# Expert tiles of a mixture-of-experts layer: weights as the stationary operand, and two weighted adds into DRAM under way

### What does this kernel compute?

```python
top_logits, top_indices = jax.lax.top_k(x @ router_w, 2)
scores = jax.nn.softmax(top_logits, axis=-1)
# every token goes to its two experts e:
g, u = jnp.split(x @ w1[e], 2, axis=-1)        # w1[e]: 256 x 1024, g and u: 512 wide
y_e = (jax.nn.silu(g) * u) @ w2[e]             # w2[e]: 512 x 256
combined = scores[0] * y_e0 + scores[1] * y_e1
shared = (jax.nn.silu(x @ w_gate) * (x @ w_up)) @ w_down
out = combined + shared
```

### What does the change do?

The blocks of `w1` (128 x 128) become stationary and the 128 transposed rows move, so gate and up come out with the inner dimension on the partitions, as the down product wants it. A tile has 48 products of 128 columns there, where it had 12 of 512. The transposes of the activation are gone: ScalarE and VectorE split it into f16 halves from SBUF. The down product of tile j-1 is done in the slot of tile j, and the transposes of the rows stand between gate and up. The adds count on two semaphores, even and odd tiles. An add waits for the one two tiles earlier, and for its neighbour before it only where the two tiles have different experts (`fence`); rows that pad a tile are added to four spare blocks of `shared_d` instead of one.

```diff
     t32["region"] = np.broadcast_to(REGION * np.arange(EXPERTS), (P, EXPERTS))
     t32["upto"] = np.broadcast_to(np.tri(EXPERTS).reshape(1, -1), (P, EXPERTS * EXPERTS))
     t32["mhalf"] = np.full((P, HEADS), -0.5)
+    t32["fence"] = np.broadcast_to(16 * ((np.arange(TILES + 1) + 1) // 2), (P, TILES + 1))
     t32["iotat"] = np.broadcast_to(np.arange(TILES + 1), (P, TILES + 1))
     t16 = {"ident": np.eye(P), "before": np.triu(np.ones((P, P)), 1), "ones": np.ones((P, P))}
     empty = np.zeros((META, 4), np.int32)
     empty[:, 0] = np.arange(META) % P
-    empty[:, 2] = TOKENS + np.arange(META) % P
+    empty[:, 2] = TOKENS + np.arange(META) % (2 * P)
+    empty[SPARE:, 2] += 2 * P
     return (np.concatenate([np.asarray(t32[n], f) for n, _ in _F32], 1),
             np.concatenate([np.asarray(t16[n], np.float16) for n, _ in _F16], 1), empty)
...
     rows_d = nc.dram_tensor("rows_d", (TOKENS, D), F32, kind="Internal").ap()
     res_d = nc.dram_tensor("res_d", (TOKENS, D), F32, kind="Internal").ap()
-    shared_d = nc.dram_tensor("shared_d", (TOKENS + P, D), F32, kind="Internal").ap()
+    shared_d = nc.dram_tensor("shared_d", (TOKENS + 4 * P, D), F32, kind="Internal").ap()
     meta_d = nc.dram_tensor("meta_d", (META, 4), I32, kind="Internal").ap()
     xf = x.rearrange("b n d -> (b n) d")
     outf = out.rearrange("b n d -> (b n) d")
...
                     slot(m * 4 + i, i, m)
             for j in range(TILES // 4 * 4, TILES + 2):
                 slot(j, j % 4, j // 4)
+
+        def half_of(j, i, m):
+
+            return j // 2 if isinstance(j, int) else m * 2 + i // 2
 
         def has(j, shift):
...
             for c in range(2, CPS):
                 load_x(0, c)
             sp.dma_start(meta_d, empty).then_inc(meta_empty, 16)
-            sp.dma_start(shared_d[TOKENS:, :], xf[0:P, :]).then_inc(meta_empty, 16)
+            sp.dma_start(shared_d[TOKENS:, :], xf[0:4 * P, :]).then_inc(meta_empty, 16)
             for i, w in enumerate((w_gate, w_up)):
                 sp.dma_start(rawGU[:, :, i * SHARED:(i + 1) * SHARED], w.rearrange(row, p=P)).then_inc(set_in[2], 16)
             sp.dma_start(rawDn, w_down.rearrange(row, p=P)).then_inc(set_in[2], 16)
...
                 if has(j, 0):
                     at_j = bass.ds(first_row(j), C)
                     if not isinstance(j, int) or j >= 4:
-                        sp.wait_ge(added, 16 * (j - 3))
+                        sp.wait_ge(added[i % 2], 16 * (half_of(j, i, m) - 1))
                     with nc.allow_non_contiguous_dma(reason="one index a row"):
                         sp.dma_start(sidx[i % 4][:, :], meta_d[at_j, 2:3]).then_inc(sidx_in[i % 4], 16)
                 if isinstance(j, int) and j < SEQS:
...
                     sp.dma_start(cx[:, j * 4:j * 4 + 4, :], res_d[at_g, :].rearrange(four, p=P)).then_inc(known_in, 16)
 
             run_tiles(sp, tile_slot)
-            sp.wait_ge(added, 16 * TILES)
+            for k in range(2):
+                sp.wait_ge(added[k], 16 * ((TILES + 1 - k) // 2))
             for g in range(SEQS):
                 if g >= 4:
                     sp.wait_ge(c_in[g % 4], 16)
...
             rows_T(0, 0, 0)
 
             def tile_slot(j, i, m):
+                def gate_or_up(half, e):
+                    bank = (A0, A1, A2, A3)[2 * (i % 2) + half]
+                    for q in range(INTER // P):
+                        cols = slice(half * INTER + q * P, half * INTER + (q + 1) * P)
+                        last = product(bank[:, q * P:(q + 1) * P], [([w1s[:, bass.ds(e, 1), a, k, cols] for a in range(2)],
+                                                                     [eT[:, i % 2, a, k, :] for a in range(2)]) for k in range(KT)])
+                    last.then_inc(gu_ready, 1)
+
                 if has(j, 0):
                     e = pe.value_load(owner[0:1, bass.ds(j, 1)], min_val=0, max_val=EXPERTS - 1)
                     pe.wait_ge(eT_lo, j + 1)
                     if not isinstance(j, int) or j >= 2:
                         pe.wait_ge(e_act, j - 1)
-                    for half in range(2):
-                        product((A0, A1, A2, A3)[2 * (i % 2) + half][:, :],
-                                [([eT[:, i % 2, a, k, :] for a in range(2)],
-                                  [w1s[:, bass.ds(e, 1), a, k, half * INTER:(half + 1) * INTER] for a in range(2)])
-                                 for k in range(KT)]).then_inc(gu_ready, 1)
+                    gate_or_up(0, e)
                 if has(j, 1):
                     rows_T(j + 1, i + 1, m)
+                if has(j, 0):
+                    gate_or_up(1, e)
                 if has(j, -1):
-                    pe.wait_ge(e_act, j)
-                    if not isinstance(j, int) or j >= 2:
-                        pe.wait_ge(ea_lo, j - 1)
-                    for q in range(INTER // P):
-                        last = nc.tensor.transpose(A4[:, q * P:(q + 1) * P], eg[:, (i - 1) % 2, q * P:(q + 1) * P], ident)
-                    last.then_inc(aT_ready, 1)
-                if has(j, -2):
-                    e = pe.value_load(owner[0:1, bass.ds(j - 2, 1)], min_val=0, max_val=EXPERTS - 1)
-                    pe.wait_ge(ea_lo, j - 1)
-                    if isinstance(j, int) and j == 2:
+                    e = pe.value_load(owner[0:1, bass.ds(j - 1, 1)], min_val=0, max_val=EXPERTS - 1)
+                    pe.wait_ge(ea_lo, j)
+                    if isinstance(j, int) and j == 1:
                         pe.wait_ge(piece_free, UNITS * PIECES)
-                    if not isinstance(j, int) or j >= 4:
-                        pe.wait_ge(res_copied, j - 3)
-                    product(FB[i % 2][:, 0:D], [([eaT[:, i % 2, a, q, :] for a in range(2)],
-                                                 [w2s[:, bass.ds(e, 1), a, q, :] for a in range(2)])
-                                                for q in range(INTER // P)]).then_inc(res_ready, 1)
+                    if not isinstance(j, int) or j >= 3:
+                        pe.wait_ge(res_copied, j - 2)
+                    product(FB[(i - 1) % 2][:, 0:D], [([eaT[:, (i - 1) % 2, a, q, :] for a in range(2)],
+                                                       [w2s[:, bass.ds(e, 1), a, q, :] for a in range(2)])
+                                                      for q in range(INTER // P)]).then_inc(res_ready, 1)
 
             run_tiles(pe, tile_slot)
...
                 if has(j, 0):
                     e = act.value_load(owner[0:1, bass.ds(j, 1)], min_val=0, max_val=EXPERTS - 1)
                     act.wait_ge(gu_ready, 2 * j + 1)
+                    if not isinstance(j, int) or j >= 2:
+                        act.wait_ge(ea_lo, j - 1)
                     nc.scalar.activation(eg[:, i % 2, :], (A0, A2)[i % 2][:, :], ACT.Silu,
                                          scale=exp_scale[:, bass.ds(e, 1), 1:2].rearrange("p a b -> p (a b)")).then_inc(e_silu, 1)
                 if has(j, 1):
                     rows_hi(j + 1, i + 1)
+                if has(j, 0):
+                    act.wait_ge(e_act, j + 1)
+                    if not isinstance(j, int) or j >= 2:
+                        act.wait_ge(res_ready, j - 1)
+                    nc.scalar.activation(eaT[:, i % 2, 0, :, :].rearrange("p q t -> p (q t)"), eg[:, i % 2, :], ACT.Copy).then_inc(ea_hi, 1)
                 if has(j, -1):
-                    act.wait_ge(aT_ready, j)
-                    nc.scalar.activation(eaT[:, (i - 1) % 2, 0, :, :].rearrange("p q t -> p (q t)"), A4[:, :], ACT.Copy).then_inc(ea_hi, 1)
-                if has(j, -2):
-                    act.wait_ge(res_ready, j - 1)
-                    act.wait_ge(weighed, j - 1)
-                    if not isinstance(j, int) or j >= 6:
-                        act.wait_ge(added, 16 * (j - 5))
-                    nc.scalar.activation(res[(i - 2) % 4][:, :], FB[i % 2][:, 0:D], ACT.Copy,
-                                         scale=scale_of[:, bass.ds(j - 2, 1)]).then_inc(res_copied, 1)
+                    act.wait_ge(res_ready, j)
+                    act.wait_ge(weighed, j)
+                    if not isinstance(j, int) or j >= 5:
+                        act.wait_ge(added[(i + 1) % 2], 16 * (half_of(j, i, m) - (1 if i % 2 else 2)))
+                    nc.scalar.activation(res[(i - 1) % 4][:, :], FB[(i - 1) % 2][:, 0:D], ACT.Copy,
+                                         scale=scale_of[:, bass.ds(j - 1, 1)]).then_inc(res_copied, 1)
 
             run_tiles(act, tile_slot)
...
             nc.vector.scalar_tensor_tensor(start[:, :], k32("iotat"), float(P), start_f[:, :], ALU.mult, ALU.add).then_inc(tables_ready, 1)
             while left:
                 piece_left()
-
-
             dve.wait_ge(tables_ready, 2)
+            then(nc.vector.tensor_tensor(same[:, 1:], owner[:, 1:], owner[:, 0:TILES], ALU.is_equal))
+            nc.vector.scalar_tensor_tensor(fence[:, 1:], same[:, 1:], -16.0, k32("fence")[:, 1:], ALU.mult, ALU.add).then_inc(tables_ready, 1)
```

(41 more changed lines are left out.)

### Where does the old version spend its time?

How to read it: one execution, slowest core, us unless ns; L and a number is a source line. 1 busy time by engine, 2 the same in 40 slices (tenths; PEclk the granted TensorE clock), 3 DMA queues, 4 the chain that set the end, 5 groups by cost and what they waited for, 6 DMA issues and landing times. The chain is left out here.

```text
span 1079.3 us, 27523 instructions
## 1 busy us (share of the span) xinstructions
PE 907.0 (84%) x7886; PEld 642.1 (59%) x7887; DVE 683.4 (63%) x1806; ACT 577.8 (54%) x1145; POOL 598.1 (55%) x643
## 2 busy tenths in 40 slices
PE   3468989988988988899899887699999999999800
PEld 1245667766776766666667665366666666666500
DVE  4867688797788787876987875144444444344325
ACT  3545656667666657656666553144444444444314
POOL 2154656757566676756667455235555555555437
PEclk9678999999999999999999998799999999999955
DMA  8011212212222212222122110354333333333354
GB/s 279 20 54 55 87 47 75 90 50 84 68 73 74 78 63 68 63 63 78 54 73 89 41 61 21 98 124 74 54 59 59 57 56 55 57 57 55 41 158 173
DMA packets 84533, 80.55 MB, mean 75 GB/s; under 512 B 29168, under 2 KB 77440, under 8 KB 84320
## 3 DMA queue, kind: packets, MB, share of 16 engines
q1 hardware_dynamic: 68768, 61.13, 18.6%
q0 software_dynamic: 15712, 18.76, 10.9%
HBM read 53.63 MB, written 26.91 MB: 75 GB/s over the span
## 5 line engine op out<-in xcount | busy, mean ns | idle before, releaser
L529 PE MATMUL bank<-w1s,eT 128*128 x852 | 197.5, 382 | 4.1 <-DVE eT L1412 3.2
L529 PE MATMUL bank<-rT,wF 128*128 128x256 f16 x1536 | 193.5, 278 | 1.2 <-DVE rT L1239 1.0
L1583 POOL DMA_INDIRECT shared_d<-res,sidx x71 | 112.4, 1583 | 142.6 <-DMA shared_d<-res,sidx 119.3
L529 PEld LDWEIGHTS bank<-rT,wF 128*128 128x128 f16 x1536 | 148.3, 99 | 31.3 <-issue 3.0
L529 PEld LDWEIGHTS bank<-w1s,eT 128*128 128x128 f16 x852 | 83.7, 98 | 93.2 <-issue 10.1
L1431 DVE SCALAR_TENSOR_TENSOR eg<-bank,exp_scale,eg 128x512 f32<-128x512 f32 x71 | 53.3, 751 | 134.1 <-PE bank L529 133.2
L1196 DVE SCALAR_TENSOR_TENSOR sd<-bank,sc,c 128x512 f32<-128x512 f32 x128 | 95.0, 744 | 25.1 <-PE bank L615 25.1
L529 PE MATMUL bank<-wA,xT 128*128 128x512 f16 x384 | 99.9, 399 | 7.8 <-DVE wA L1096 4.9
L529 PE MATMUL bank<-w2s,eaT 128*128 x852 | 104.7, 273 | 0.6 <-issue 0.5
L1510 POOL TENSOR_TENSOR rcs<-qk,c 128x1024 f32<-128x1024 f32 x32 | 76.5, 2390 | 37.0 <-ACT qk L946 36.6
L529 PE MATMUL bank<-wF,aT 128*128 128x256 f16 x768 | 90.4, 276 | 6.6 <-DVE aT L1112 6.6
(11 more groups left out here) (189 smaller groups left out, 1718.4 us busy)
## 6 DMA issues: line engine op xcount, KB each, us to landing
stage<-in_L_ffn_w SPq DMA_DIRECT2D x48, 512.0 KB
xin<-in_L_attn_x SPq DMA_DIRECT2D x32, 128.0 KB, 2.2
res_d<-x SPq DMA_DIRECT2D x32, 128.0 KB, 1.7
rows_d<-rows SPq DMA_DIRECT2D x32, 128.0 KB
shared_d<-ysh SPq DMA_DIRECT2D x32, 128.0 KB
cx<-res_d SPq DMA_DIRECT2D x8, 512.0 KB, 4.0
cs<-shared_d SPq DMA_DIRECT2D x8, 512.0 KB, 5.5
out<-cs SPq DMA_DIRECT2D x8, 512.0 KB, 2.8
```

What stands on the lines that cost most here:

```text
L529: last = nc.tensor.matmul(bank, left, right, start=i == 0, stop=i == len(steps) - 1)
L1583: nc.gpsimd.indirect_dma_start(out=shared_d[:, :], in_=res[k][:, :], in_offset=None, out_offset=bass.IndirectOffsetOnAxis(ap=sidx[k][:, 0: ...
```

### What were the times without the change?

| what | value |
|---|---|
| time, median of 3 (lowest, highest) | 1095.41 us (1077.59, 1099.38) |
| the profiled execution's own time | 1081.15 us |
| its span in the profile | 1079.3 us |
| TensorE busy | 907.0 us (84%) |
| VectorE / ScalarE / GpSimd busy | 683.4 / 577.8 / 598.1 us |
| mean granted TensorE clock | 0.941 of full speed |

### Did it help?

Slower: a run takes 14.6% more time than it did.

| kernel | median us (lowest to highest) | ratio to before, 95% interval |
|---|---|---|
| before | 1086.5 (1076.86 to 1099.38) | |
| after | 1250.37 (1238.22 to 1260.69) | 1.146 (1.139 to 1.152) |

A forecast was written before the change was run, and what follows sets the result against it. It took a full TensorE to bound the expert stage at 4.5 us a tile, adds just under it. Striking out 0.44 us of transposes on 71 tiles takes 31 us from the profiled 1081 us: 1050 us, range 1035 to 1078 us.

The forecast's parts named there:

- The work of the array: TensorE in the expert stage: dropping the activation's transposes saves 0.44 us a tile, 4.5 to 4.1 us, 31 us over 71 tiles.
- the rate of a burst at fixed addresses: Gate and up on TensorE: 48 products at attention's transpose spacing of 0.053 us cost 2.56 us, against 2.55 us before.
- The way to be slower: Products of w1: weight loads end to end at 0.098 us make 6.2 us a tile, about 1200 us; slower given 0.08.
- The adds: GpSimd's serial adds run just under TensorE's 4.5 us a tile; with two under way, the last may drain a few us sooner.

### Why was the prediction wrong?

The main cause: with the `w1` blocks stationary, TensorE's own instruction queue sets the pace. It works out the address of each block in a register (32 register instructions a tile for `w1`, 8 before) and reads the tile's expert twice, in order, between products that can follow each other every 56 ns. With the expert read once and used for all tiles, which leaves out the choice of the expert and with it all work on the addresses in the loop, the same 48 weight loads and products a tile ran 56 ns apart without a gap, still addressed by registers. The kernel took 1038.7 us instead of 1238.2 us: 200 us. (Single times here are the lowest of four runs of each kernel.) The traces say the same: at the full granted clock a tile took 4.21 us instead of 7.07 us, and 70 x 2.86 us is 200 us. The forecast was 1050 us, with a range of 1035 to 1078 us.

**The work of the array: right.** The forecast had 48 products of 128 columns at 0.053 us, 0.22 us for the transposes of the rows and 1.31 us for the down product, 4.1 us a tile, and 31 us less in all. With the experts fixed, so that the queue had neither readings nor register addresses, a tile took 1.34 + 0.22 + 1.34 + 1.31 = 4.21 us. That kernel took 1034.2 us beside 1061.7 us for the old products with the same new waits of the adds, 27 us less. Everything else of the change is in that kernel as well, so none of it is the cause of the loss. The weight loads, 98 ns long each, do hide behind the stream.

**The step that failed: the rate of a burst at fixed addresses was taken for the rate of this loop.** The forecast said that the 48 products "cost 2.56 us, so w1 neither gains nor loses", by attention's f16 transposes, 0.053 us apart. Those have the shape but read fixed addresses. The products of `w1` had two register instructions for every three products, these started about 0.125 us apart, and so the products ran about 84 ns apart, 4.0 us a tile instead of 2.56 us; a further 1.15 us a tile (0.65 + 0.50 in the tile that starts at 807.78 us of the profile after) was idle time ahead of the down product and of gate, in which the queue read the owner and worked out the first address. Before, both were hidden: a product of 512 columns kept the array at work for 0.21 us, and the queue ran ahead, so that the owner for a down product was loaded at 800.5 us and the product began at 802.69 us. The line of that load in the kernel before:

```profile
L825 PEldq TENSOR_LOAD <-owner x1: 302/302/302, 800.5 to 800.5; - x1
```

**The way to be slower: near in size, another mechanism.** The forecast's rival was weight loads laid end to end, 98 ns each, and about 1200 us. The loads were not the limit, and that the measured 1250 us lies near that number is chance. With the low halves of `w1` at fixed addresses, which takes away 16 register instructions a tile and no load, the products went to 56 ns and the kernel to 1097.4 us. The Trainium skill, page TensorE: Matmul & The Clock Gate, section Back-to-back issue gap, states about 81 ns for a sustained stream of load and product pairs of 128 columns. The 84 ns of the changed kernel look like that figure, but the measurement decides: with the register instructions gone the same stream held 56 ns through the whole stage. That is the figure that the Trainium skill, same page and section, gives for an isolated product with no time counted for its load. The page Perfetto Trace Analysis of the Trainium skill, section Sequencer Loop, says that the sequencer pushes engine instructions into a queue but starts control instructions itself; the trace agrees as far as it shows this, by the 46 ns records of register instructions that stand in TensorE's queue between the loads.

**How much is which.** The parts don't add up singly, since what is taken out of the queue also hides what is left. One more reading of the owner a tile cost 44 us, 0.62 us each; if the two that are there cost as much each (an estimate), they account for up to 88 of the 204 us between the changed kernel (1238.2 us) and the one with neither readings nor register addresses (1034.2 us). Taking out half of the `w1` register instructions gave 141 us, the other half another 22 us (1075.5 us), and the rest (the `w2` addresses and the readings) 41 us. The kernel before, timed again beside these, took 1076.9 to 1082.8 us at its lowest, so a few us of each of these differences mean nothing. Whether a register instruction takes its time in being run or in being fetched was not told apart; from 800 to 900 us after the change the DMA view lists no instruction queue.

**The adds: the bound was misplaced, the direction right.** The forecast put TensorE's 4.5 us ahead of the adds, and "a few us" on their drain. In the kernel before, an add waited for the landing of the one ahead of it. The adds came every 4.74 us over the stage, slower than the 4.54 us that TensorE needs for a tile, so that four of them were still to start after TensorE's last product (1020.8 us), the last at 1036.9 us. With the new waits of the adds alone, on the old products, TensorE's last product started at 1017.5 us and the last add at 1020.5 us, 16.4 us sooner; the kernel took 1061.7 us, 0.974 of before. The gain is the wait that is gone, and not two adds at once: 65 of 70 adds still started after the one ahead of them had landed. In the changed kernel this gain is out of reach: at 7 us a tile no add is late, and of GpSimd's idle time before the adds the profile put 4.2 us of the whole stage down to an add before.

### What carries over to other kernels?

When an operand is chosen at run time, count the register instructions and value loads that TensorE's queue must run for each tile, and set them against the time that the products between them keep the array at work; a TensorE that is busy all the time with long products can hide them, as it did here before the change, and splitting the products into four times as many took that cover away. The rate of a burst at fixed addresses is the price of the array alone: before using it, look at the queue's own rows at the line of the new products. Idle time put down to "issue" while every other engine grew less busy was the sign here that the queue was the bound; in the kernel with `w1` at fixed addresses the profile put such idle time down to VectorE, so the order of the queue's own rows has to be read.

### What did the runs show of the hardware?

- A register instruction, 46 ns by its record, cost at least 84 ns of TensorE's queue where it was the bound: three products took 252 ns with two of them and 168 ns with one. There, two in a row started about 0.125 us apart, with weight loads between them.
- Operands addressed by registers are not slow in themselves: with addresses worked out beforehand, weight loads and products of 128 columns ran 56 ns apart.
- The reading of one value from SBUF into TensorE's queue cost 0.62 us when nothing hid it.
- An indirect add into DRAM landed 3.8 us (median) after its start when adds came one at a time. Two at once were rare in these runs: the last two adds of the changed kernel, the second of which started 1.9 us before the first had landed, landed after 3.8 us each. What two at once cost over a whole stage was not measured.
